# A selective-scan kernel: GpSimd's two products of a state made one instruction

## The chip, the cores and the metric

One core of one Trainium2 chip runs the whole program. The metric is the device time of one execution in microseconds (us), as the median of several runs. Engines are called PE (TensorE), DVE (VectorE), ACT (ScalarE), POOL (GpSimd) and SP (SyncE, which issues the DMAs).

## The reference

The input is x of 2 batches x 1024 positions x 128 features. Four blocks are added to it in turn, each on a layer-normalised copy: a Mamba block, a feed-forward block (FFN) with a sine in it, an attention block, and the FFN again. The change is in the Mamba block's selective scan. With 256 inner channels e and 16 states n it computes

```
dA = exp(delta[e] * A[e, n])
h  = dA * h + (delta[e] * u[e]) * B[n]      # over the 1024 positions
y[e] = sum over n of h[e, n] * C[n]
```

and later `y = (y + u * D) * silu(z)` and a projection back to 128 features. The sum of h * C over the states is what the change touches.

## The kernel before

The channels are two halves of 128 (`EH = 2`, index h), one channel on each partition. The positions go in chunks of 512 (`CH`): chunks q = 0 and 1 are batch 0, q = 2 and 3 batch 1. In a chunk the 16 states are taken one after the other. Numbered through, there are 64 states: 0 to 15 in chunk 0, 16 to 31 in chunk 1, 32 to 47 in chunk 2, 48 to 63 in chunk 3. Each engine has its own list of instructions, written out by hand, and runs it strictly in order; semaphores tie the lists together. For one state these steps are made:

- PE spreads the row B[n] over the 128 partitions by a matmul into a PSUM bank (`b_row`, line 1307). There is one such bank, so the row of a state is made when the row before has been used.
- DVE multiplies it with delta * u of each half into `dbu` (`drive`, line 948), two instructions. For every fourth state (r = 3) POOL makes the second half instead, two states ahead (line 510, behind the products of r = 1, from rows that a DMA spread).
- ACT writes exp(delta * A) of each half into PSUM (`decays`, line 663), behind the scan of the state before.
- DVE scans along the 512 positions, one instruction for each half, into `hs` (`scan`, line 965). `hs`, `dbu` and `prod` have 4 slots (`SLOTS`), two for each state, so a slot is used again two states later, and a scan waits until POOL has made the product that read the slot.
- POOL multiplies `hs` by the row C[n], which a DMA has spread over the partitions (`c_all`), into `prod` (`products`, line 505): one instruction for each half.
- PE adds the product to y by a matmul with the identity (`y_sum`, line 1313): two PE instructions for each half. PE does this for a state within its step for the next one.

DVE's list is: the drives of state n+1, the scans of state n, then side work. PE's list for state n is: the B row of n+2, which waits for the drives of n+1; the sums of state n-1, which wait for its products; then side work. ACT's list is: the decays of state n, then side work. The side work is other stages of the program, dealt out over the states by the table `BESIDE` in batch 0 (the convolution, the x, z, dt and B/C projections of the later chunks, their copies out of PSUM by ACT, layer norms on DVE). In batch 1 it is the attention of batch 0: `scores` (line 1410), DVE's `row_max` (line 1061), softmax on ACT, transposes (line 1421) and `p_v` (line 1430). At the end of a chunk DVE's `gate` (line 984) waits for all sums of the chunk. After chunk 1 two groups of the FFN follow, after chunk 3 four more, then the attention of batch 1 and the last two groups of the FFN. In an FFN group PE's `up` (line 1363) is followed by ACT, by DVE's `minus_part` (line 1014), ACT's sine, and DVE's `quantum` and `relu` (lines 1022, 1028).

Single steps that the prediction names: `norm_step` on DVE (lines 835 and 859), `variance` (line 830), `b3_rest` (line 918), and POOL's `delta_u` (line 531) and `add_b2` (line 517, whose second operand is one row read four times).

Of the kernel before, what the change touches and what calls it, by code (L numbers as in the profile page):

```python
# [13 lines left out]
ALU = mybir.AluOpType  # L14
# [5 lines left out]
P = 128  # L20
BATCH, SEQ, D = 2, 1024, 128
TILES = SEQ // P
E, NST, RANK, KCONV = 256, 16, 64, 4
EH = E // P
F = 512
FC = F // P
CH = 512
# [3 lines left out]
SLOTS = 4  # L31
STEPS = NST * EH
NPT = 4
# [125 lines left out]
def build(nc, hidden, norm_w, w_in, conv_w, w_x, w_dt, b_dt, a_log, d_param, w_out,  # L159
          w_q, w_k, w_v, w1, b1, phases, q_real, q_imag, w2, b2, out):  # L160
    with ExitStack() as ctx:
        def sb(name, shape, dt=F32):
            return ctx.enter_context(nc.sbuf_tensor(name, shape, dt))

        def sem(name):
            return ctx.enter_context(nc.semaphore(name))
# [58 lines left out]
        c_all = sb("c_all", [P, NST, CH])  # L225
        dbu = sb("dbu", [P, SLOTS, CH])
        hs = sb("hs", [P, SLOTS, CH])
        b_rows = sb("b_rows", [P, NST // NPT, CH])
        prod = sb("prod", [P, SLOTS, CH])
# [69 lines left out]
        c_loaded = sem("c_loaded")  # L299
# [5 lines left out]
        h_ready = sem("h_ready")  # L305
        prod_ready = sem("prod_ready")
        y_added = sem("y_added")
# [39 lines left out]
        def is0(v):  # L347
            return isinstance(v, int) and v == 0
# [10 lines left out]
        def flat(ap):  # L359
            return ap.rearrange("p a t -> p (a t)")  # L360
# [78 lines left out]
        def _(pool):  # L439
            chain = Chain(pool, pool_chain)  # L440
            g = nc.gpsimd
# [50 lines left out]
            def products(q, i, r):  # L492

                k = i * (2 * NPT) + (q * STEPS + 2 * r)
                c_row = flat(c_all[:, bass.ds(i * NPT + r, 1), :])
                for h in range(EH):
                    if h == 0 and r % 2 == 0:
                        pool.wait_ge(c_loaded, i * 32 + (16 * (q * NST // 2 + r // 2 + 1)))
                    pool.wait_ge(h_ready, k + (h + 1))
                    if not (q == 0 and is0(i) and r < 2):  # L500
                        pool.wait_ge(y_added, k + (h + 1 - SLOTS))
                    if not isinstance(i, int):
                        pool.nop(nofuse=True)
                    sl = (2 * r + h) % SLOTS
                    g.tensor_tensor(prod[:, sl, :], hs[:, sl, :], c_row, ALU.mult).then_inc(prod_ready, 1)  # L505
                if r == 1:
                    b, c = q // NCH, q % NCH
                    pool.wait_ge(b_loaded, 16 * (q + 1))
                    pool.wait_ge(du_ready, q + 1)
                    g.tensor_tensor(dbu[:, SLOTS - 1, :], b_rows[:, i, :], du[:, b, 1, c * CH:(c + 1) * CH], ALU.mult)\  # L510
                        .then_inc(pool_dbu_ready, 1)
# [26 lines left out]
            for q in range(NCH):  # L538
                for n in range(NST):
                    products(q, n // NPT, n % NPT)  # L540
                    beside(NST * q + n)
# [5 lines left out]
            for m in range(2 * NST):  # L547
                products(NCH + m // NST, m % NST // NPT, m % NPT)
                if m == 5:
                    delta_u(NCH + 1)  # L550
                if m == 26:
                    normalise(4)
# [1030 lines left out]
```

## Time and profile before

| | us |
|---|---|
| median of 3 runs | 467.49 (466.95 to 469.21) |
| the profiled execution | 466.86 |
| its span, first to last instruction | 465.1 |
| DVE busy in the span | 378.2 (81%) |
| PE busy in the span | 377.9 (81%) |
| POOL busy in the span | 258.5 (56%) |
| ACT busy in the span | 254.6 (55%) |
| POOL's 128 products of line 505 | 163.2 |

The profile is of one execution. Start times are counted from the first instruction. A row of the timeline gives the start, the length, the engine, the line of the kernel, the operation, what is written and read, and the number of instructions that the row merges; in brackets stands the idle time ahead of it and what ended that. "issue" is idle time for which the profile shows no releaser.

### The profile page before, as it was taken

To read this page: it belongs to the slowest core of one execution; us is meant where nothing else is said; L and a number is where in the kernel's file an instruction comes from. 1 tells how busy PE (TensorE), PEld (TensorE's weight loads), DVE (VectorE), ACT (ScalarE), POOL (GpSimd) and SP (SyncE) were. 2 spreads that over 40 slices of the span, in tenths; PEclk is the share of its full clock that TensorE was granted. 3 is DMA by queue.
4 is the path that set the end of the run, shared out by engine and by line. 5 is a ranking of instruction groups with operands and counts; after the bars stand their busy time and mean duration, and the time that the engine had idled before them with its cause. 6 is when DMAs were issued, how large, how long until landed. Compare 5 with 4: busy or idle time off the path is not lost. (4 is left out here: it accounts for less than half of the span.)

```text
span 465.1 us, 4869 instructions
## 1 busy us (share of the span) xinstructions
PE 377.9 (81%) x1392; PEld 217.3 (47%) x1392; DVE 378.2 (81%) x645; ACT 254.6 (55%) x443; POOL 258.5 (56%) x259
## 2 busy tenths in 40 slices
PE   1959979978884995778799959998978877799794
PEld 0414434433431444554355425653646564577663
DVE  5989989997896998698999996999965983456465
ACT  2265678544556476554656643554565773434472
POOL 4818857765594992158777863778653505000530
PEclk9979979998899898779999988998999999999987
DMA  6235413460041233001212240000000000000001
GB/s 188 66 105 165 144 49 138 136 177 5 0 134 52 91 99 90 1 0 47 90 45 92 86 95 1 1 1 0 2 0 0 24 0 23 1 1 1 0 1 46
DMA packets 18027, 25.54 MB, mean 55 GB/s; under 512 B 2192, under 2 KB 7120, under 8 KB 18000
## 3 DMA queue, kind: packets, MB, share of 16 engines
q1 hardware_dynamic: 18000, 25.23, 17.9%
q8 instruction: 11, 0.18, 0.2%
q14 instruction: 16, 0.13, 0.1%
HBM read 23.92 MB, written 1.31 MB: 54 GB/s over the span
## 5 line engine op out<-in xcount | busy, mean ns | idle before, releaser
L505 POOL TENSOR_TENSOR prod<-hs,c_all 128x512 f32<-128x512 f32 x128 | 163.2, 1298 | 81.5 <-DVE hs L965 61.2
L1313 PE MATMUL ps<-prod,ident 128*128 128x512 f32 x256 | 131.6, 637 | 7.3 <-DVE y L984 6.2
L663 ACT ACTIVATE ps<-delta,a_sb 128x512 f32<-128x512 f32 x128 | 87.9, 691 | 73.7 <-DVE hs L965 73.1
L965 DVE TENSOR_TENSOR_SCAN hs<-ps,state,dbu 128x512 f32<-128x512 f32 x64 | 78.2, 1264 | 8.2 <-issue 7.7
L965 DVE TENSOR_TENSOR_SCAN hs<-ps,dbu 128x512 f32<-128x512 f32 x64 | 74.3, 1205 | 6.1 <-ACT ps L663 2.8
L1313 PEld LDWEIGHTS ps<-prod,ident 128*128 128x128 f32 x256 | 51.0, 202 | 57.8 <-issue 40.5
L948 DVE TENSOR_TENSOR dbu<-ps,du 128x512 f32<-128x512 f32 x112 | 72.0, 678 | 4.0 <-PE ps L1307 3.1
L456 POOL TENSOR_TENSOR rstd<-var_eps,minus_half 128x4 f32<-128x4 f32 (+1 forms) x15 | 16.8, 1121 | 98.2 <-DVE var_eps L830 93.7
L1307 PE MATMUL ps<-b,bsel 96*128 96x512 bf16 x64 | 26.1, 408 | 34.6 <-DVE dbu L948 32.6
L1377 PE MATMUL ps<-w_sb,u 128*128 128x128 f32 x256 | 40.5, 308 | 14.1 <-DVE u L1028 14.0
L1377 PEld LDWEIGHTS ps<-w_sb,u 128*128 128x128 f32 x256 | 36.9, 217 | 25.4 <-DVE u L1028 21.5
L1363 PE MATMUL ps<-xnT,w_sb 128*128 128x512 f32 x64 | 37.2, 680 | 7.2 <-ACT xnT L585 4.2
L1022 DVE SCALAR_TENSOR_TENSOR u<-delta,coef,ps 128x512 f32<-128x512 f32 x32 | 23.8, 745 | 14.4 <-ACT delta L694 14.0
L1430 PEld LDWEIGHTS ps<-ebuf,delta 128*128 128x128 f32 x256 | 30.9, 192 | 8.6 <-issue 8.6
L1061 DVE TENSOR_REDUCE mx<-ps 128x1 f32<-128x1024 f32 x16 | 19.4, 1212 | 17.7 <-PE ps L1410 17.7
L1272 PE MATMUL ps<-xnT,wconv 128*128 128x512 f32 x64 | 33.0, 649 | 0.7 <-ACT xnT L585 0.7
L1430 PE MATMUL ps<-ebuf,delta 128*128 128x128 f32 x256 | 31.3, 275 | 2.0 <-issue 2.0
L1410 PE MATMUL ps<-du 128*128 128x512 f32 x64 | 32.4, 630 | 0.7 <-ACT du L585 0.7
L1307 PEld LDWEIGHTS ps<-b,bsel 96*128 96x128 bf16 x64 | 6.3, 99 | 56.1 <-DVE dbu L948 49.6
L717 ACT ACTIVATE zs<-ps,negm 128x1024 f32<-128x1024 f32 x16 | 17.8, 1117 | 24.7 <-DVE negm L1063 24.7
L1014 DVE SCALAR_TENSOR_TENSOR s2buf<-s2buf,sbuf_ 128x512 f32<-128x512 f32 x32 | 24.4, 761 | 8.0 <-ACT s2buf L690 8.0
L694 ACT ACTIVATE delta<-s2buf 128x512 f32<-128x512 f32 x32 | 20.1, 629 | 17.4 <-DVE s2buf L1014 17.4
(123 smaller groups left out, 515.0 us busy)
## 6 DMA issues: line engine op xcount, KB each, us to landing
c_all<-bc_scratch SPq DMA_DIRECT2D x32, 512.0 KB, 3.7
b_rows<-bc_scratch SPq DMA_DIRECT2D x4, 1024.0 KB, 8.4
out_dram<-x_tok SPq DMA_DIRECT2D x4, 256.0 KB, 2.3
x_tok<-ttn_a_hidden_states_dram SPq DMA_DIRECT2D x2, 256.0 KB, 3.3
hs<-in_L_attn_a_conv_w_dram SPq DMA_DIRECT2D x1, 512.0 KB, 5.1
x_tok<-ttn_a_hidden_states_dram SPq DMA_DIRECT2D x1, 512.0 KB, 4.2
w_sb<-in_L_ffn_W_dram SPq DMA_DIRECT2D x2, 256.0 KB, 3.8
win_sb<-in_L_attn_a_W_in_dram SPq DMA_DIRECT2D x1, 256.0 KB, 4.2
```

Source lines behind the costliest of these rows:

```text
L505: g.tensor_tensor(prod[:, sl, :], hs[:, sl, :], c_row, ALU.mult).then_inc(prod_ready, 1)
L663: s.activation(ps[:, DA + h, :], delta[:, b, h, c * CH:(c + 1) * CH], ACT.Exp, scale=a_sb[:, h, bass.ds(i * NPT + r, 1)]).then_inc(dA_read ...
L948: v_.tensor_tensor(dbu[:, (2 * r + h) % SLOTS, :], ps[:, BB, :], du[:, b, h, c * CH:(c + 1) * CH], ALU.mult)\
L965: v_.tensor_tensor_scan(hs[:, sl, :], ps[:, DA + h, :], dbu[:, sl, :], initial, ALU.mult, ALU.add)\
L1014: v_.scalar_tensor_tensor(part[:, sl, :], whole[:, sl, :], ROUND, turn[:, sl, :], ALU.subtract, ALU.subtract)\
L1272: ins = mm(ps[:, bank, :], wconv_v[:, tap, h, :], xnT[:, b, tap + c * CH:tap + (c + 1) * CH], start=(tap == 0), stop=(tap == KCONV - 1))
L1307: mm(ps[:, BB, :], flat(bsel[:, bass.ds(i * NPT + r, 1), :]), b3[:, b, c * CH:(c + 1) * CH], start=True, stop=True).then_inc(B_ready, 1)
L1313: mm(ps[:, YY + h, :], ident[:, :], prod[:, (2 * r + h) % SLOTS, :], start=is0(i) and r == 0, stop=True, skip_group_check=True).then_inc(y ...
L1363: mm(ps[:, UP[(U - first) % 3], :], w1_v[:, U % FC, :], xT_of(b)[:, cols(h)], start=True, stop=True).then_inc(hid_in_psum, 1)
L1377: ins = mm(ps[:, SUM[g_ % 2], i * D:(i + 1) * D], act_sb[:, U % SLOTS, i * P:(i + 1) * P], w2_sb[:, f, :], start=(f == 0 and i == 0), stop ...
L1410: ins = mm(ps[:, bank + t, :], kt, qT(b)[:, t * CH:(t + 1) * CH], start=True, stop=True)
L1430: ins = mm(ps[:, bank, 0:D], pT[:, par, i, :], vt[:, i, :], start=(i == 0), stop=(i == TILES - 1))
```

## The change

POOL's two instructions for a state become one over both halves: 128 partitions x (2 x 512) elements. The C row is one operand with a broadcast over the two halves. It waits for both scans and, for the slots of `prod`, for both sums of two states before; its end raises `prod_ready` by 2 at once. No other engine's list is changed.

```diff
-                c_row = flat(c_all[:, bass.ds(i * NPT + r, 1), :])
-                for h in range(EH):
-                    if h == 0 and r % 2 == 0:
-                        pool.wait_ge(c_loaded, i * 32 + (16 * (q * NST // 2 + r // 2 + 1)))
-                    pool.wait_ge(h_ready, k + (h + 1))
-                    if not (q == 0 and is0(i) and r < 2):
-                        pool.wait_ge(y_added, k + (h + 1 - SLOTS))
-                    if not isinstance(i, int):
-                        pool.nop(nofuse=True)
-                    sl = (2 * r + h) % SLOTS
-                    g.tensor_tensor(prod[:, sl, :], hs[:, sl, :], c_row, ALU.mult).then_inc(prod_ready, 1)
+                c_row = c_all[:, i * NPT + r:i * NPT + r + 1, :].to_broadcast([P, EH, CH])
+                if r % 2 == 0:
+                    pool.wait_ge(c_loaded, i * 32 + (16 * (q * NST // 2 + r // 2 + 1)))
+                pool.wait_ge(h_ready, k + EH)
+                if not (q == 0 and is0(i) and r < 2):
+                    pool.wait_ge(y_added, k + (EH - SLOTS))
+                sl = 2 * r % SLOTS
+                g.tensor_tensor(prod[:, sl:sl + EH, :], hs[:, sl:sl + EH, :], c_row, ALU.mult).then_inc(prod_ready, EH)
```

## Rows read from the trace of the kernel before

**Rows 1.** Busy time by engine, 31 to 170 us: PE, PEld, DVE, ACT, POOL.

```profile
31.00:170.00 139.00, 117.90 (x279) 51.75 (x280) 125.87 (x171) 83.29 (x148) 99.16 (x81) 0.91 0.31 100
```

**Rows 2.** Groups of POOL's instructions by line and shape: busy, mean ns, idle before.

```profile
L505 POOL TENSOR_TENSOR prod<-hs,c_all 128x512 f32<-128x512 f32 x128 | 163.2, 1298 | 81.5 <-DVE hs L965 61.2 <-PE ps L1313 13.9 <-issue 4.9
...
L531 POOL TENSOR_TENSOR du<-delta,u 128x1024 f32<-128x1024 f32 x2 | 4.7, 2358 | 0.0
```

**Rows 3.** Timeline of POOL from 341 us: two additions of the repeated b2 row.

```profile
341.43 2.50 POOL L517 TENSOR_TENSOR x_tok<-x_tok,b_sb 128x512 f32<-128x512 f32 x2
```

**Rows 4.** Waits: who waited for whom, us in total, times, longest.

```profile
DVE dbu L948 <- PE ps L1307: 3.1, 5, 0.7
```

**Rows 5.** Timeline around the products of state 34 (PE, ACT, DVE).

```profile
217.85 1.88 PE L1313 MATMUL ps<-prod,ident 128*128 128x512 f32 x4
219.56 1.05 PE L1404 MATMUL ps<-wv_sb,xnT 128*128 128x128 f32 x8
...
220.66 0.59 ACT L585 COPY ebuf<-ps 128x512 f32<-128x512 f32 x1 [2.46 <-PE ps L1404]
...
214.05 2.34 DVE L965 TENSOR_TENSOR_SCAN hs<-ps,dbu 128x512 f32<-128x512 f32 x2 [2.26 <-ACT ps L663]
...
221.92 2.34 DVE L965 TENSOR_TENSOR_SCAN hs<-ps,dbu 128x512 f32<-128x512 f32 x2 [0.93 <-DVE dbu L948]
```

**Rows 6.** Timeline around the products of states 37 and 38 (PE, DVE, POOL).

```profile
235.28 1.88 PE L1313 MATMUL ps<-prod,ident 128*128 128x512 f32 x4
...
238.93 1.21 DVE L1061 TENSOR_REDUCE mx<-ps 128x1 f32<-128x1024 f32 x1
...
226.65 2.48 POOL L505 TENSOR_TENSOR prod<-hs,c_all 128x512 f32<-128x512 f32 x2 [0.87 <-DVE hs L965]
...
230.32 2.35 POOL L531 TENSOR_TENSOR du<-delta,u 128x1024 f32<-128x1024 f32 x1
```

**Rows 7.** Timeline around the products of state 25 (POOL, PE).

```profile
148.36 2.94 POOL L505 TENSOR_TENSOR prod<-hs,c_all 128x512 f32<-128x512 f32 x2 [4.66 <-DVE hs L965]
...
151.35 3.62 PE L1313 MATMUL ps<-prod,ident 128*128 128x512 f32 x4
```

**Rows 8.** Timeline at the crossing from chunk 2 to chunk 3 (PE, DVE).

```profile
259.08 2.35 PE L1313 MATMUL ps<-prod,ident 128*128 128x512 f32 x4 [0.36 <-POOL prod L505]
261.27 1.88 PE L1410 MATMUL ps<-du 128*128 128x512 f32 x4
...
264.95 1.95 PE L1430 MATMUL ps<-ebuf,delta 128*128 128x128 f32 x16
266.73 0.38 PE L1307 MATMUL ps<-b,bsel 96*128 96x512 bf16 x1
...
256.47 2.33 DVE L965 TENSOR_TENSOR_SCAN hs<-ps,dbu 128x512 f32<-128x512 f32 x2
...
267.15 1.29 DVE L948 TENSOR_TENSOR dbu<-ps,du 128x512 f32<-128x512 f32 x2 [0.68 <-PE ps L1307]
```

**Rows 9.** Timeline of DVE at the end of chunk 1.

```profile
162.12 2.45 DVE L965 TENSOR_TENSOR_SCAN hs<-ps,state,dbu 128x512 f32<-128x512 f32 x2
...
169.78 1.64 DVE L1014 SCALAR_TENSOR_TENSOR s2buf<-s2buf,sbuf_ 128x512 f32<-128x512 f32 x1
```

**Rows 10.** The costliest groups of the page, line 1014: busy, mean ns, idle before.

```profile
L1014 DVE SCALAR_TENSOR_TENSOR s2buf<-s2buf,sbuf_ 128x512 f32<-128x512 f32 x32 | 24.4, 761 | 8.0 <-ACT s2buf L690 8.0
```

**Rows 11.** Timeline of POOL and DVE: operations that read and write SBUF alone.

```profile
55.80 2.50 POOL L505 TENSOR_TENSOR prod<-hs,c_all 128x512 f32<-128x512 f32 x2
...
56.14 3.84 DVE L859 TENSOR_SCALAR xn<-x_tok,mv,rstd 128x128 f32<-128x128 f32 x8
...
72.86 1.76 DVE L918 TENSOR_TENSOR b_rest<-xdb,b 96x512 f32<-96x512 f32 x1
...
316.78 0.20 DVE L830 TENSOR_SCALAR var_eps<-mv 128x4 f32<-128x4 f32 x1
```

**Rows 12.** Timeline of PE at the B row of state 8.

```profile
61.17 0.61 PE L1307 MATMUL ps<-b,bsel 96*128 96x512 bf16 x1 [3.11 <-DVE dbu L948]
```

## The prediction

> **What bounds the kernel now.** I read the busy times by stage first: in 31 to 170 us, batch 0's scan, DVE is busy 125.87 of 139 us and PE 117.90, POOL 99.16 [rows 1]. So DVE sets the pace, PE runs close behind it, and POOL has room. The groups of POOL's instructions say the same: in front of its 128 products it sits idle 81.5 us, most of it waiting for DVE's scans [rows 2]. Time saved on POOL itself is therefore worth nothing while the scan loop keeps its pace; only *when* its products end can matter. Next I read the waits for DVE's side: its drives wait for PE's B row at only 5 places, 3.1 us in all [rows 4]. These, and places where ACT waits for PE, are where lateness of PE becomes lateness of DVE. Last I went through the timeline of each engine in the two scan stages, state by state, asking when PE begins the sums of a state against when the new instruction could end.
>
> **The new instruction.** How long it is has two bounds. Below: POOL's multiplication of 128x1024 takes 2.36 [rows 2]. Above: two products in a row take 2.50, and two additions that repeat a row also 2.50, so a repeated operand costs nothing that shows [rows 2, 3]. I take 2.36, the row of the same shape; 2.50 adds 0.14 to each term below. It starts when the second scan is done, about 0.09 later (the gap that the products keep from a scan), so both halves are ready 2.45 us behind the second scan. Today a product takes about 1.27, the first half starts behind the first scan, some 1.15 earlier, so the first half is there about 0.2 behind the second scan and the second half about 1.4. **The first half comes about 2.2 us later, the second about 1.0.** PE needs the two halves one after the other, 0.86 each (its sums of a state take 1.71 from start to next start [rows 5]).
>
> **What costs nothing.** The 64 instructions, waits and signals removed come out of POOL's idle time [rows 2]. DVE's scan two states later needs the slot: for state 34 the pair ends at 216.39 + 2.45 = 218.84 and the scan of state 36 starts at 221.92 [rows 5], 3 us of cover; states whose pair follows POOL's `dbu` keep about 1.5. SP's loads of C rows wait for the products of the chunk before, 16 states ahead. ACT waits for no product. Where PE begins the sums more than 2.45 behind the second scan, in about 40 of the 64 states, nothing changes. Cover gone, PE waits, and in its list stand the side work and the next B row.
>
> **Where PE's wait reaches DVE.** State 34 in full: its scans end at 214.05 + 2.34 = 216.39, the pair at 218.84; PE began the sums at 217.85, so +1.0. Behind them stands the V projection (219.56), whose copy ACT already awaits (220.66), then the decays of state 36, whose scan DVE already awaits, 0.93 idle [rows 5]. Nothing is left to absorb it: **+1.0**.
> State 38: products of 37 begin at 226.65, so the new pair at about 227.77, to 230.13; `dbu` 1.27, `delta_u` 2.35, then the pair of 38 to 236.1, where PE began its sums at 235.28. Scores follow at once and DVE's row maximum starts the moment they end (238.93) [rows 6]: **+0.8**.
> State 25: products end at 151.30 today and PE begins at 151.35. The new pair ends at 148.36 + 1.18 + 2.36 + 0.44 (what today's 2.94 has over 2.50, a DVE operation on the port) = 152.34 [rows 7]: +1.0, and ACT's z copies and then a B row that DVE awaits come behind. State 19 is the same, damped to 0.6 by a smaller wait behind it. Together **+1.6**.
> Crossing of chunks 2 and 3: scans of state 45 end at 258.80, the pair at 261.25; PE began at 259.08. Sums to 262.96, scores (today 261.27) 1.72 to 264.68, a B row 0.4, the sums of 46 1.72 to 266.8, the product of probabilities and V 1.78 to 268.6, then the B row that stands at 266.73 and that DVE awaits with 0.68 idle [rows 8]: **+1.8**. The crossing of chunks 0 and 1 has two waits of this kind and less PE work: **+0.9**.
> End of chunk 1: four scans stand without drives between them, so POOL is the late one. Scans of state 29 end at 164.57, its pair at 167.0, `dbu` 168.3, the pair of 30 at 170.65, of 31 at 173.0. Today line 1014 starts at 169.78 and ends at 171.42, where it takes 0.76 in the mean [rows 9, 10]; it waits for the POOL instruction in progress, then takes 0.55. New end 173.6, +2.2; the gate behind it follows with **+2.0**. At the end of chunk 3 PE is the late one anyway: **+0.25**.
> Sum of this part: 1.0 + 0.8 + 1.6 + 1.8 + 0.9 + 2.0 + 0.25 = 8.35.
>
> **Where DVE waits for the longer instruction itself.** Operations of DVE with SBUF alone at both ends stretch when POOL runs: line 918 takes 1.76, line 859's eight 3.84, line 1014's one 1.64 against a mean of 0.76, and each ends just behind the end of a product [rows 9 to 11]. Scans and drives, which read PSUM, don't. So a held operation waits for the rest of one POOL instruction, and that becomes up to 2.36 - 1.27 = 1.1 longer. Line 859: its second operation meets the pair of state 6, +0.9; DVE has idle time of its own behind it, but PE's B row of state 8 waits for the drive (3.11 idle [rows 12]), and the B/C projection, its copy and ACT's decays follow: +0.9. Line 918 at 72.86: +0.65. Line 830 twice in chunk 3, today with 0.2 just at the end of a product [rows 11]: +1.0 each. Line 835 early in chunk 0: +0.5. Sum **4.05**.
> That an operation waits for the whole of the instruction is seen here for 1.27 us products. The Trainium skill, SBUF — State Buffer, section "SBUF: two separate sides", states that the port pair which DVE and GpSimd share is an exclusive lock for the whole instruction, whichever starts first, which speaks against a longer GpSimd instruction. By that rule the sum is as above; were a held operation let in after half the pair, this part would be nil and the sum 8.35.
>
> **The sum.** 8.35 + 4.05 = 12.4 on the profiled execution's 466.86 gives 479.3; that execution is 0.63 under the median of 467.49, so I put the forecast at **479**. Bounds: nothing of the second part and half of the first gives 471; 2.50 a pair at some 13 places (+1.8) and a further late place or two of 1 us give 483.
>
> **Rivals.**
> *Absorbed.* PE's list has idle time at many B rows, where it waits for DVE ([rows 12] is one), and the new waits only move it forward. For it: 40 of 64 states have cover. Against it: the places above are those where ACT or DVE already waits for PE. It would give 467 to 469, chance 0.09.
> *Only PE's waits count.* A held DVE operation that comes right behind a scan reaches the port before POOL, so the second part is nil: 466.9 + 8.35 = 475. It stands inside the range; chance 0.17 within slower.
> *Faster, through DVE's side operations.* Today a product is always in progress when the second scan ends; after the change POOL is idle then, 0.09 us long, and an operation behind the scan goes first. Priced by the stretched ones: line 918 back from 1.76 to about 0.7, line 859 from 3.84 to about 2.1, and one or two like them, some -3 us: 464. It decides the sign only if PE's waits are absorbed too, since they alone cost 8. Chance 0.03.
> *The pair is no single 2.4 us instruction*: the repeated row makes it slow, say 1.42 a half as in a stretched product. Then each of 13 places costs 0.4 to 0.5 more, 485. Against it stand the two additions with a repeated row [rows 3]. Chance 0.05.
>
> **How the numbers follow.** The forecast has 0.66, the rivals 0.09, 0.17, 0.03 and 0.05. A difference under 0.5% (2.3 us) can't be told from none, so faster is 0.03, same 0.09, slower 0.88. The range from 470.5 to 484 leaves out *absorbed*, *faster* and about half of the last.
>
> **What would show it.** POOL's line 505 with 64 instructions of about 2.36, begun 0.1 behind the second scan. PE idle ahead of line 1313 with "POOL prod" as the releaser at states 34 to 36, 45 and 29 to 31, where today it has next to none; the scan of state 36 with 1.9 idle ahead of it, and the B row at the crossing into chunk 3 some 1.8 later against the scans of state 45. Line 1014 at the end of chunk 1 waiting for the last pair. Behind 345 us, where no product is left, lengths as before. The prediction is wrong if these waits show and DVE's idle time in 31 to 337 us has not grown, or if the pair takes over 2.6.

## The result and the profile after

The changed kernel takes **480.51 us** (median of 6 runs, 479.6 to 481.08), the kernel before 467.88 on the same chips (6 runs, 466.62 to 469.21): a ratio of 1.0269, 95% interval 1.0245 to 1.0293. It is slower by 12.6 us; 479.0 was forecast, in a range of 470.5 to 484. The profiled execution is one of 481.08, with a span of 479.3, 14.2 more than the span before. Behind the change, line numbers are 3 lower (505 is 502, 1313 is 1310, 948 is 945, 1028 is 1025).

The total also moves with the clock that TensorE is granted. The kernel before ran in 462.0 to 464.1 us at a mean granted clock of 0.953, and in 465.3 to 470.6 at 0.928 to 0.943, and one test kernel below (the last two pairs alone) has two runs at 463 to 465 (0.946 to 0.953) and four at 473 to 475 (0.911 to 0.915). So causes are read from single places of the timeline, and totals serve as a second witness. A single place carries the clock too where 1.2 GHz was granted just ahead of it; it is put down to the pair where the kernels with the pair there show it and those without it don't.

First POOL itself: the groups of its instructions by line and shape (busy, mean ns, idle before and what ended it), changed kernel.

```profile
L502 POOL TENSOR_TENSOR prod<-hs,c_all 128x1024 f32<-128x1024 f32 x64 | 152.9, 2392 | 104.0 <-DVE hs L962 75.1 <-issue 14.3 <-DMA c_all<-bc_scratch 7.4
```

Sixty-four instructions of 2.39 us in the mean. Against [rows 2] POOL's products became 10 us cheaper, and its idle time ahead of them grew from 81.5 to 104.0. The row of C that is read twice costs nothing that shows (line 531, of the same shape, took 2.36).

The waits (in total, times, longest, us) show who pays, changed kernel:

```profile
PE ps L1310 <- POOL prod L502: 16.9, 21, 1.9
...
DVE dbu L945 <- PE ps L1304: 6.6, 7, 1.7
```

PE's sums wait for POOL 21 times, and DVE's drives wait 6.6 us in 7 places for the B row, where [rows 4] has 3.1 in 5. The busy times of the scan part (PE, PEld, DVE, ACT, POOL), 31 to 337 us before and 31 to 348 after, say what that is worth to DVE. Before:

```profile
31.00:337.00 306.00, 259.47 (x821) 134.53 (x822) 278.12 (x405) 173.35 (x314) 207.66 (x179) 0.91 0.22 68
```

After, the same 405 DVE instructions:

```profile
31.00:348.00 317.00, 261.40 (x821) 133.03 (x822) 280.32 (x405) 173.19 (x314) 196.27 (x115) 0.93 0.20 66
```

In 11 us more, DVE is busy 2.2 us longer (held operations) and idle 8.8 us longer (36.7 against 27.9). That is most of the loss, in the two forms that the prediction gave it.

**A late sum.** Timeline around state 34, changed kernel (PE, ACT, DVE, POOL), to be held against [rows 5]:

```profile
225.32 1.98 PE L1310 MATMUL ps<-prod,ident 128*128 128x512 f32 x4 [1.01 <-POOL prod L502]
227.14 1.05 PE L1401 MATMUL ps<-wv_sb,xnT 128*128 128x128 f32 x8
...
228.24 0.58 ACT L582 COPY ebuf<-ps 128x512 f32<-128x512 f32 x1 [3.74 <-PE ps L1401]
...
220.35 2.34 DVE L962 TENSOR_TENSOR_SCAN hs<-ps,dbu 128x512 f32<-128x512 f32 x2 [2.53 <-ACT ps L660]
...
229.50 2.34 DVE L962 TENSOR_TENSOR_SCAN hs<-ps,dbu 128x512 f32<-128x512 f32 x2 [2.21 <-issue]
...
222.92 2.35 POOL L502 TENSOR_TENSOR prod<-hs,c_all 128x1024 f32<-128x1024 f32 x1 [1.98 <-DMA c_all<-bc_scratch]
```

The scans of state 34 end at 220.35 + 2.34 = 222.69, and the pair runs from 222.92 to 225.27 (the row puts its wait down to the DMA, which came in with the second scan and last). PE starts the sums of state 34 at 225.32 after 1.01 idle, 2.63 behind the second scan (1.46 before). The V projection, ACT's copy (2.46 idle before, 3.74 now) and the scan of state 36 (0.93 idle before, 2.21 now) each stand behind it. The scan starts 1.27 later than the steps before it account for.

**The crossing from chunk 2 to 3**, changed kernel (PE, DVE), against [rows 8]:

```profile
269.82 1.98 PE L1310 MATMUL ps<-prod,ident 128*128 128x512 f32 x4 [1.59 <-POOL prod L502]
...
277.07 0.38 PE L1304 MATMUL ps<-b,bsel 96*128 96x512 bf16 x1
...
264.96 2.33 DVE L962 TENSOR_TENSOR_SCAN hs<-ps,dbu 128x512 f32<-128x512 f32 x2
...
277.49 1.29 DVE L945 TENSOR_TENSOR dbu<-ps,du 128x512 f32<-128x512 f32 x2 [1.28 <-PE ps L1304]
```

From the scans of state 45 to the B row that DVE awaits it is 12.11 us now (264.96 to 277.07) and was 10.26 (256.47 to 266.73): 1.85 more.

**Held operations**, changed kernel (DVE, POOL), against [rows 9, 11]:

```profile
73.64 0.68 DVE L915 TENSOR_TENSOR b_rest<-xdb,b 96x512 f32<-96x512 f32 x1
...
325.60 1.32 DVE L827 TENSOR_SCALAR var_eps<-mv 128x4 f32<-128x4 f32 x1
...
324.56 2.35 POOL L502 TENSOR_TENSOR prod<-hs,c_all 128x1024 f32<-128x1024 f32 x1 [0.83 <-PE ps L1310]
...
175.80 1.99 DVE L1011 SCALAR_TENSOR_TENSOR s2buf<-s2buf,sbuf_ 128x512 f32<-128x512 f32 x1 [1.59 <-ACT s2buf L687]
...
172.58 4.66 POOL L502 TENSOR_TENSOR prod<-hs,c_all 128x1024 f32<-128x1024 f32 x2
```

A few numbers per partition (line 827, 0.20 in [rows 11]) take 1.32, since a pair runs until 326.91. Line 1011 ends 0.55 behind the end of the pair of state 31 (177.24). But line 915, at 1.76 in [rows 11], takes 0.68: it comes right behind a scan and finds POOL idle.

**The tail.** From the first of the last scans (334.17 before, 344.93 after) to the end of the span it is 3.46 us longer. Changed kernel (POOL, DVE, PE):

```profile
345.19 4.66 POOL L502 TENSOR_TENSOR prod<-hs,c_all 128x1024 f32<-128x1024 f32 x2 [2.24 <-DVE hs L962]
...
353.62 2.94 POOL L514 TENSOR_TENSOR x_tok<-x_tok,b_sb 128x512 f32<-128x512 f32 x2
...
355.36 1.48 DVE L1025 TENSOR_SCALAR u<-u,b_sb 128x512 f32<-128x512 f32 x1
...
356.90 1.17 PE L1374 MATMUL ps<-w_sb,u 128*128 128x128 f32 x8 [3.02 <-DVE u L1025]
...
364.29 3.77 PE L1360 MATMUL ps<-xnT,w_sb 128*128 128x512 f32 x4 [0.77 <-ACT xnT L582]
```

Kernel before, the same three steps of DVE and PE (its additions of b2 are [rows 3]):

```profile
344.40 0.47 DVE L1028 TENSOR_SCALAR u<-u,b_sb 128x512 f32<-128x512 f32 x1
...
344.92 1.16 PE L1377 MATMUL ps<-w_sb,u 128*128 128x128 f32 x8 [2.04 <-DVE u L1028]
...
351.95 2.08 PE L1363 MATMUL ps<-xnT,w_sb 128*128 128x512 f32 x4 [0.77 <-ACT xnT L585]
```

Two things happen. POOL's last pair ends about a microsecond later against the scans, so do its normalise and its additions of b2. In the kernel before these additions ended at 343.93, ahead of DVE's `relu` (line 1028, 344.40); now they run until 356.56 and cover it (line 1025, 355.36): it takes 1.48 instead of 0.47, and PE's first `down` waits 3.02 instead of 2.04. Then the four `up` matmuls take 3.77 instead of 2.08: the granted clock is at its lower level, 1.2 GHz. Busy times of that stretch, with the granted clock as the third number from the end, changed kernel:

```profile
357.90:368.20 10.30, 9.04 (x28) 6.18 (x27) 4.88 (x16) 3.87 (x6) 0.00 (x0) 0.50 0.00 0
```

Kernel before:

```profile
346.80:350.20 3.40, 3.23 (x13) 2.97 (x14) 3.10 (x9) 1.62 (x3) 0.00 (x0) 0.50 0.00 0
```

It lasts 10.2 us in place of 3.4. The clock fell about a microsecond behind the wait for `relu` in the changed kernel (3.02 idle until 356.90) and about 2 us behind it before (2.04 until 344.92). Over the whole span 1.2 GHz was granted for about as long in both, 66.8 us and 67.0 before: 19.0 behind the last scans in place of 12.4, and less ahead of them.

### The profile page after: what moved, and what is told of

It reads as the page before. It is cut to its first block and busy times, and to the rows that moved or that the text cites. A ratio compares the mean times of both kernels' runs of the same rounds, so it can differ in the third digit from the quotient of the medians.

```text
span 479.3 us, 4775 instructions
## 1 busy us (share of the span) xinstructions
PE 383.6 (80%) x1392; PEld 217.4 (45%) x1392; DVE 382.8 (80%) x645; ACT 254.0 (53%) x443; POOL 247.7 (52%) x195
## 5 line engine op out<-in xcount | busy, mean ns | idle before, releaser
L502 POOL TENSOR_TENSOR prod<-hs,c_all 128x1024 f32<-128x1024 f32 x64 | 152.9, 2392 | 104.0 <-DVE hs L962 75.1
L1310 PEld LDWEIGHTS ps<-prod,ident 128*128 128x128 f32 x256 | 48.4, 199 | 80.7 <-issue 41.0
L1374 PE MATMUL ps<-w_sb,u 128*128 128x128 f32 x256 | 42.7, 320 | 15.7 <-DVE u L1025 15.7
L1374 PEld LDWEIGHTS ps<-w_sb,u 128*128 128x128 f32 x256 | 38.8, 227 | 27.4 <-DVE u L1025 23.9
L1360 PE MATMUL ps<-xnT,w_sb 128*128 128x512 f32 x64 | 38.2, 696 | 6.6 <-ACT xnT L582 3.5
L1011 DVE SCALAR_TENSOR_TENSOR s2buf<-s2buf,sbuf_ 128x512 f32<-128x512 f32 x32 | 25.6, 800 | 10.3 <-ACT s2buf L687 10.3
L1407 PE MATMUL ps<-du 128*128 128x512 f32 x64 | 30.3, 595 | 0.7 <-ACT du L582 0.7
```

What stands on the lines that cost most here:

```text
L502: g.tensor_tensor(prod[:, sl:sl + EH, :], hs[:, sl:sl + EH, :], c_row, ALU.mult).then_inc(prod_ready, EH)
L1011: v_.scalar_tensor_tensor(part[:, sl, :], whole[:, sl, :], ROUND, turn[:, sl, :], ALU.subtract, ALU.subtract)\
L1310: mm(ps[:, YY + h, :], ident[:, :], prod[:, (2 * r + h) % SLOTS, :], start=is0(i) and r == 0, stop=True, skip_group_check=True).then_inc(y ...
L1360: mm(ps[:, UP[(U - first) % 3], :], w1_v[:, U % FC, :], xT_of(b)[:, cols(h)], start=True, stop=True).then_inc(hid_in_psum, 1)
L1374: ins = mm(ps[:, SUM[g_ % 2], i * D:(i + 1) * D], act_sb[:, U % SLOTS, i * P:(i + 1) * P], w2_sb[:, f, :], start=(f == 0 and i == 0), stop ...
L1407: ins = mm(ps[:, bank + t, :], kt, qT(b)[:, t * CH:(t + 1) * CH], start=True, stop=True)
```

## The experiments

Theory: the loss sits at some 17 states, in two kinds. At 11 of them PE's sums begin later and DVE feels it; at 6 a DVE operation between SBUF and SBUF is held by the longer instruction. The rivals: the cost is spread over all 64 pairs (the form itself); only one kind counts; or the single signal, not the later start, does it. "Before" is the kernel before in runs on the same chip.

| kernel | median us (range, runs) | before | ratio, 95% interval |
|---|---|---|---|
| both scans awaited, two products | 477.63 (475.24–478.35, 5) | 468.39 | 1.0247, 1.0147–1.0347 |
| one signal, two products | 465.87 (465.17–469.54, 10) | 468.39 | 0.998, 0.994–1.0021 |
| both of these | 479.16 (476.56–484.42, 4) | 468.39 | 1.0252, 1.0145–1.0359 |
| pair, `variance` as a reduction | 479.59 (478.86–480.91, 4) | 468.39 | 1.0283, 1.0199–1.0367 |
| pair in 17 covered states | 469.59 (465.01–471.36, 12) | 467.53 | 1.0023, 0.9989–1.0057 |
| pair in the 17 named states | 480.47 (478.21–483.59, 6) | 467.53 | 1.0271, 1.022–1.0322 |
| quarters | 466.43 (464.75–469.07, 10) | 467.53 | 1.0011, 0.9976–1.0047 |
| pair in the 11 of late sums | 483.97 (479.97–484.29, 6) | 467.49 | 1.034, 1.0297–1.0384 |
| pair in the 6 of held operations | 470.73 (468.97–472.43, 12) | 467.49 | 1.007, 1.0043–1.0098 |
| pair in the last 2 states | 473.14 (463.08–474.93, 6) | 467.43 | none: see the result |
| pair in all but the last 2 | 476.02 (475.11–478.56, 6) | 467.43 | 1.0198, 1.0159–1.0237 |

Against the expectations below, both scans awaited (472 to 474), the reduction (477.5 to 478.5) and the 11 states (at most 481) came out slower, and one signal (471 to 472) and all but the last 2 (477 to 479.3) faster.

In what follows a step is the shift of a state's first scan against the kernel before, less the shift of the state ahead of it, worked out from DVE's timelines.

**Covered states and named states.** The pair only in the states of a tuple, the two products (behind `else`) elsewhere.

```diff
+                if q * NST + i * NPT + r in PAIRS:
...
+                else:
...
```

17 states where PE begins the sums late enough anyway:

> The one instruction in 17 states alone (4, 7, 8, 15, 16, 18, 20, 26, 32, 39, 40, 43, 47, 48, 50, 54, 60), those where before PE began the sums later than a pair would end, and with nothing of DVE's or POOL's behind them that the prediction named; two products in the 47 others. Theory 'the end of the pair, at certain states': 467 to 469 us, no difference. Rival 'the form, evenly' (each pair costs the same wherever it stands): 17/64 of 12.5 us, +3.3: 471 to 472.

17 states of the prediction's places (2, 5, 6, 9, 13, 14, 19, 25, 29, 30, 31, 34, 37, 38, 45, 58, 61):

> The one instruction in 17 states alone (2, 5, 6, 9, 13, 14, 19, 25, 29, 30, 31, 34, 37, 38, 45, 58, 61), those that the prediction named; two products in the 47 others. Theory 'the end of the pair, at certain states': these hold about 11 of the 12.4 us of the sum: 476 to 480 us. 'The form, evenly': +3.3, 471 to 472, as with the 17 covered states.

The same number of pairs costs 0.2% in the one (an interval that holds zero, and whose upper end of 2.7 us is under the 3.3 of an even cost) and 2.71% in the other, as much as all 64. So the instruction's form costs nothing by itself that shows, and the loss ahead of the tail is made at the places named. That the 17 cost as much as the 64 is chance in part: up to the scan of state 63 their trace is 13.6 us behind the kernel before and then loses 0.7 more, where the changed kernel loses 10.8 and 3.5. One of the differences is the step at state 36, 2.94 in place of 1.27, with 1.2 GHz granted for 3.4 us just ahead of that scan; another is the tail, which is not among the named states.

**The two kinds apart.** The 11 states of late sums (13, 14, 19, 25, 29, 30, 31, 34, 37, 38, 45):

> The one instruction in 11 states alone (13, 14, 19, 25, 29, 30, 31, 34, 37, 38, 45), those where the prediction has PE's sums late, two products in the 53 others. Theory 'late sums and held DVE': the 8.1 us of these places, 475 to 477 us. Theory 'late sums only', which the split pair and the reduce speak for: all of the loss, 478 to 481.

The 6 of held operations (2, 5, 6, 9, 58, 61):

> The one instruction in 6 states alone (2, 5, 6, 9, 58, 61), those where the prediction has DVE waiting for the longer instruction, two products in the 58 others. Theory 'late sums and held DVE': 4 us, 471 to 472.5. Theory 'late sums only': 467 to 469.

The late sums alone cost 16.5 us, more than all 64 pairs: the totals of the two kinds don't add up to the loss. One place tells why. PE at the crossing from chunk 2 to 3, 11 states (line 1324 is 1313 of before):

```profile
272.41 3.57 PE L1324 MATMUL ps<-prod,ident 128*128 128x512 f32 x4 [2.61 <-POOL prod L504]
```

PE waited 2.61 for the pair, and the four sums then took 3.57 at the lower clock, where the changed kernel's took 1.98. So the step at state 48 is 3.44 here and 1.86 there. In the same way the steps at states 22 and 41 are 2.18 and 2.81 here and 1.25 and 1.13 there. With the 17 named states PE waited 2.61 at this place as well, the sums took 1.98 and the step was 1.86. The mechanism is the same in all three; what the clock adds to it is not.

The held operations alone cost 3.2 us (0.7%). The profiled execution, 2.2 us longer than that of the kernel before, has two steps at states 59 and 62, of 1.12 and 0.83, the same as in the changed kernel; the others, one of 0.99 at state 32 among them, cancel to −0.1 up to state 63. Timeline at the first of them (DVE, POOL), 6 states:

```profile
316.67 1.32 DVE L841 TENSOR_SCALAR var_eps<-mv 128x4 f32<-128x4 f32 x1
...
315.62 2.34 POOL L504 TENSOR_TENSOR prod<-hs,c_all 128x1024 f32<-128x1024 f32 x1 [1.92 <-DVE hs L976]
```

The pair ends at 317.96, the operation at 317.99. The four early pairs left nothing: line 859's eight operations took 4.72 in place of 3.84, as the prediction had it, but the scan behind them started no later, and by state 10 the shift was gone.

**The later start and the single signal, apart.** Two products, both behind the second scan:

```diff
-                    pool.wait_ge(h_ready, k + (h + 1))
+                    pool.wait_ge(h_ready, k + EH)
```

> Two products a state as before, but the first also waits for the second scan; each half has its own signal. Theory 'late sums and held DVE': the halves end some 1.35 and 2.6 us behind the second scan, so the sums can end about 1.2 us later than before instead of 1.9 with the changed kernel; the share 1.2/1.9 of the 8.35 us for late sums, 5 us, and nothing for held DVE operations, as the instructions stay 1.27 long: 472 to 474 us. Rival 'held DVE only' (PE's waits are absorbed): 467 to 468.5. Rival 'the form' (the one instruction with the broadcast operand is what costs): 467 to 468.5.

Two products at their old times, one signal for both:

```diff
-                    g.tensor_tensor(prod[:, sl, :], hs[:, sl, :], c_row, ALU.mult).then_inc(prod_ready, 1)
+                    ins = g.tensor_tensor(prod[:, sl, :], hs[:, sl, :], c_row, ALU.mult)
+                ins.then_inc(prod_ready, EH)
```

> Two products a state, each waiting for its own scan as before, but one signal of 2 at the end of the second. Theory 'late sums and held DVE': both halves count as ready 1.4 us behind the second scan, so the sums can end 0.85 us later than before; 0.85/1.9 of 8.35 us: +3.5 to 4, 471 to 472 us. 'Held DVE only' and 'the form': 467 to 468.5, as the instructions and their starts are those of before.

Both edits at once:

> Two products a state that both wait for both scans, one signal of 2 at the end of the second: the change without the long instruction. Theory 'late sums and held DVE': both halves ready 2.6 us behind the second scan, 0.15 later than in the changed kernel, so all of its 8.35 us for late sums and 0.15 at some 13 places, but only little of the 4 us of held DVE operations: 476 to 478 us, 3 to 4 under the changed kernel. 'Held DVE only': 467 to 469. 'The form': 467 to 469. 'Late sums only' (held DVE operations cost nothing on the path): 480 to 482.

The single signal costs far less than expected: the total is that of the kernel before. Timeline of PE and POOL at state 34, one signal:

```profile
218.26 0.39 PE L1308 MATMUL ps<-b,bsel 96*128 96x512 bf16 x1 [1.32 <-DVE dbu L949]
218.59 1.98 PE L1314 MATMUL ps<-prod,ident 128*128 128x512 f32 x4
...
216.04 2.49 POOL L505 TENSOR_TENSOR prod<-hs,c_all 128x512 f32<-128x512 f32 x2 [1.63 <-DVE hs L966]
```

In PE's list the B row stands ahead of the sums, and it waits for drives that DVE makes behind the second scan. By then (218.59) both products are there (218.53), so an earlier first half is of no use. By the timelines of the kernel before, PE began the sums less than 1.4 us behind the second scan, so on the first half alone, at four of the 64 states: 29, 30, 45 and 61. State 45 is the crossing from chunk 2 to 3, and there the signal does cost. PE, one signal:

```profile
261.16 1.98 PE L1314 MATMUL ps<-prod,ident 128*128 128x512 f32 x4 [1.58 <-POOL prod L505]
```

The sums begin 1.50 behind the second scan of state 45 in place of 0.28 [rows 8], and the step at state 48 is 0.85. At the end of chunk 1 the gate ends 6.58 behind the scans of state 31 in place of 5.86. The total doesn't show these two, perhaps because the runs with one signal had the higher mean clock: 0.936 to 0.950, against 0.928 to 0.936 in all but one of the kernel before's.

At the other states the end of the second half counts, and the later start moves that. It costs 2.5% alone (1.5 to 3.5%), though unlike the changed kernel: up to state 63 it had lost 4.6 us, 3.8 more lay behind the last products.

Both edits together missed the 476 to 478 expected, yet the two late `variance` operations are freed. Timeline of the second of them (DVE, POOL), both edits:

```profile
344.04 0.17 DVE L831 TENSOR_SCALAR var_eps<-mv 128x4 f32<-128x4 f32 x1
...
342.84 2.50 POOL L505 TENSOR_TENSOR prod<-hs,c_all 128x512 f32<-128x512 f32 x2 [2.33 <-DVE hs L966]
```

It falls on the seam of the two products and takes 0.17, where the pair held it for 1.23; the steps at states 59 and 62 are −0.03 and 0.00. In chunk 0 an operation of the same kind falls into the second product and is held for 1.11 (0.89 in the changed kernel). So splitting the pair frees an operation only where it comes early enough. The gain went into other steps of this execution: 3.05 in place of 1.13 at state 41, with 1.2 GHz granted for 3.4 us just ahead of that scan, and 1.09 at state 5 and 1.32 in place of 0.28 at state 34, whose causes stay open.

**`variance` off the held path.** In the changed kernel line 827 becomes a reduction over two columns, of which one holds the constant; what is computed stays the same.

```diff
...
-                v_.tensor_scalar(var_eps[:, lo:hi], mv[:, lo:hi, 1], LN_EPS, None, ALU.add).then_inc(var_ready, 1)
+                v_.tensor_reduce(var_eps[:, lo:hi], mv[:, lo:hi, 1:3], AX_X, ALU.add).then_inc(var_ready, 1)
...
```

> The changed kernel, with the layer norms' variance + eps (line 827) made by a reduce over two neighbouring values instead of a tensor_scalar, an operation that should not wait for POOL as the batch-norm statistics don't. In the changed kernel three of these are held, 0.89, 1.32 and 1.23 us instead of 0.17. Theory 'late sums and held DVE': these three fall to about 0.2 and the steps of the scans behind them go, some 2.5 to 3 us: 477.5 to 478.5. 'Late sums only': the rows fall, the time stays at 480 to 481. 'The form': 480 to 481.

The two steps at states 59 and 62 are gone, and the operation takes 0.16 with the pair running. The total hardly moved: other steps grew where 1.2 GHz was granted for 3.4 us just ahead of the scan and was not in the changed kernel (2.94 in place of 0.88 at state 25, 2.83 in place of 1.13 at state 41). The repair is right in its place; a gain of 2 us in the total is not shown.

**Shorter instructions.** The kernel before with each product in two of 256 columns (quarters of a state), the signal behind the second:

```diff
-                    g.tensor_tensor(prod[:, sl, :], hs[:, sl, :], c_row, ALU.mult).then_inc(prod_ready, 1)
+                    for t in range(0, CH, CH // 2):
+                        ins = g.tensor_tensor(prod[:, sl, t:t + CH // 2], hs[:, sl, t:t + CH // 2], c_row[:, t:t + CH // 2], ALU.mult)
+                    ins.then_inc(prod_ready, 1)
```

> Each product of before cut into two instructions of 256 columns, a signal at the end of each half as before. If a held DVE operation waits for the rest of the POOL instruction in progress, as the theory has it, then line 918 at state 9 falls from 1.76 to 1.1 to 1.3 us, line 1014's held one from 1.64 to 1.0 to 1.2; if it waits until POOL's queue has nothing ready, they stay or grow. A half takes about 1.45 us in two pieces, so the products of a state end some 0.3 us later, in front of PE's own turn: time 466 to 469 us.

Timeline of DVE and POOL, quarters (lines 920 and 1016 are 918 and 1014 of before):

```profile
71.22 1.22 DVE L920 TENSOR_TENSOR b_rest<-xdb,b 96x512 f32<-96x512 f32 x1
...
165.15 4.92 DVE L1016 SCALAR_TENSOR_TENSOR s2buf<-s2buf,sbuf_ 128x512 f32<-128x512 f32 x1 [0.24 <-ACT s2buf L692]
...
162.76 5.54 POOL L506 TENSOR_TENSOR prod<-hs,c_all 128x256 f32<-128x256 f32 x8
168.22 1.30 POOL L519 TENSOR_TENSOR x_tok<-x_tok,b_sb 128x512 f32<-128x512 f32 x1
```

Line 918's operation is held less, 1.22 in place of 1.76 [rows 11], as expected of a shorter instruction. Line 1014's is held far longer, 4.92 where 1.0 to 1.2 was expected: POOL had quarters ready one behind the other and then the addition of b2, and all of them went first. That is the other outcome that the expectation names, waiting until POOL's queue has nothing ready. The time is that of the kernel before.

**The tail.** Two kernels for the term that the prediction had too small; the expectations call `relu` the addition of b1. The pair at states 62 and 63 alone:

> The pair only at states 62 and 63, two products elsewhere. Theory A (POOL's list behind the last pair is late, its b2 addition then holds DVE's addition of b1, line 1028 of before): up to the scan of state 63 no shift beyond 0.3 us; the last product ends 3.7 instead of 2.75 behind the start of the last scans; the addition of b1 takes 1.48 instead of 0.47 and the first `down` of PE starts 10.8 instead of 9.58 behind that start; the time is 1.2 above before, and up to 3.5 above if a stretch of 10.2 us at 1.2 GHz comes with it. Theory B (the longer tail of the changed kernel is the clock alone): the addition stays at 0.47, `down` at 9.58, the time within 0.5 of before.

The pair everywhere but there:

> The changed kernel with two products at states 62 and 63 only. Theory A: the steps up to state 63 as in the changed kernel (+9 to +11 in all), the addition of b1 back at 0.47, the first `down` 9.58 behind the start of the last scans, the tail 1.2 shorter than in the changed kernel, and 3.4 shorter if its 10.2 us at 1.2 GHz go too: 477 to 479.3. Theory B: the tail as in the changed kernel, 480.5.

Timeline with the last two pairs alone (DVE, POOL, PE):

```profile
341.15 1.49 DVE L1039 TENSOR_SCALAR u<-u,b_sb 128x512 f32<-128x512 f32 x1
...
339.41 2.94 POOL L528 TENSOR_TENSOR x_tok<-x_tok,b_sb 128x512 f32<-128x512 f32 x2
...
342.69 3.57 PE L1388 MATMUL ps<-w_sb,u 128*128 128x128 f32 x15 [3.05 <-DVE u L1039]
```

Timeline with all pairs but these:

```profile
353.94 0.47 DVE L1039 TENSOR_SCALAR u<-u,b_sb 128x512 f32<-128x512 f32 x1
...
350.97 2.50 POOL L528 TENSOR_TENSOR x_tok<-x_tok,b_sb 128x512 f32<-128x512 f32 x2
...
354.47 1.16 PE L1388 MATMUL ps<-w_sb,u 128*128 128x128 f32 x8 [2.04 <-DVE u L1039]
```

Two pairs at the end are enough to hold `relu` for 1.49 and to make PE wait 3.05; without them both are as before. The first `down` starts 10.8 us behind the start of the very last scan in the first kernel, 9.56 in the second and 9.58 in the kernel before. That is +1.2, and theory A's mechanism. In the second kernel the steps from state 16 on repeat those of the changed kernel within 0.1 us (1.05, 1.25, 0.45, −1.13, 0.88, 1.06, 1.63, 1.28, 1.12, 1.86, 1.13, 0.82), its tail is 0.3 shorter than before's, with 3.4 us at 1.2 GHz at this place, and its time is 4.5 under the changed kernel's. Ahead of state 16 they don't all repeat: the step at state 9 is −0.36 in place of 0.50. The first kernel's expectation of no shift up to state 63 missed (−3.5, at a higher clock), and its total gives no size. That the tail's cost has two parts is shown; why 1.2 GHz lasts 10.2 us is not: it did so with `relu` held (the changed kernel, both scans awaited) and with it not held (17 covered states, 11 states), and lasted 3.4 in two kernels where it was held (both edits, `variance` as a reduction).

## Why the prediction was right, and where it was not

The forecast's sum against the steps of the changed kernel, in us:

| term | forecast | measured |
|---|---|---|
| state 34 (scan of 36) | 1.0 | 1.27 |
| state 38 (scan of 41) | 0.8 | 1.13 |
| states 25 and 19 (scans of 28, 22) | 1.0 + 0.6 | 1.16 + 1.25 |
| crossing 2/3 (scan of 48) | 1.8 | 1.86 |
| crossing 0/1 (scan of 16) | 0.9 | 1.05 |
| end of chunk 1 (scan of 32) | 2.0 | 1.68 |
| line 830 twice (scans of 59, 62) | 2.0 | 1.12 + 0.83 |
| line 835 (scan of 3) | 0.5 | 0.41 |
| line 859 (scan of 9) | 0.9 | 0.50 |
| line 918 (scan of 10) | 0.65 | 0.00 |
| not forecast, to state 63 | – | −1.5 |
| **end of chunk 3 (tail)** | **0.25** | **3.46** |
| sum | 12.4 | 14.2 |

**The new instruction and where it reaches DVE: right.** It is 2.39 us long, and the chain of state 34 came as it was worked out. Six of the seven late sums of the scan lie within 0.35 of their terms. The seventh is state 19: its 0.6, "damped to 0.6 by a smaller wait behind it", was 1.25; nothing damped it.

**"The first half comes about 2.2 us later" was true, and of weight at few places.** At 60 of the 64 states PE began the sums too late to use the first half's earliness. At the crossing from chunk 2 to 3 it did use it: 0.85 of the 1.86 is lost with one signal alone. The terms stand, since each was taken from the pair's end against PE's start.

**Which rows of the table are the pair's.** Each is read from one execution against one. The steps at states 16, 59 and 62 are the same within 0.12 us in every kernel with the long pair (and line 827 as it was) at these places, and 0.01 or less where the kernel before stands there unchanged; so is the step at state 48, but for the 3.44 above. At the end of chunk 1 the gate ends 7.64 behind the scans of state 31 in place of 5.86, which is 1.78 of the 2.0. Two small rows are not shown to be the pair's: line 835's 0.41, as the kernel with the pair in 11 states has 0.35 there without a pair ahead of it, and line 859's 0.50, for the −0.36 above.

**The end of chunk 3 was mis-sized.** "PE is the late one anyway: +0.25" looked at the sums alone, and these are indeed only 0.3 later against the scans (351.13 − 344.93 against 340.07 − 334.17, by PE's timeline). But POOL's own list goes on behind the last product, and its additions of b2 moved onto `relu`, +1.2. The rest lies almost whole in the 1.2 GHz stretch of 10.2 in place of 3.4: from the first `down` to the end of the four `up` it is 11.16 in place of 9.11. Why that stretch was longer is open. The statement "behind 345 us, where no product is left, lengths as before" fell with it.

**Held operations: right in kind, two of four too dear.** Line 830 cost 1.95 of 2.0. Line 918 cost nothing: the rival *faster* had its mechanism right here, and once more at state 24 (−1.13), where the same line is let in first. Line 859 was held (4.47 in place of 3.84; 4.72 with the six pairs alone), but what follows it had slack, and none of it reached the scans in the kernel with six pairs. The rule named for this part, of the Trainium skill, SBUF — State Buffer, section "SBUF: two separate sides", is an exclusive lock, for the whole instruction, to whichever starts first; the trace agrees with line 827's 1.32 and with line 915's 0.68.

**Not forecast** are +0.46 (line 827 held once in chunk 1, 0.89 in place of 0.17; with the reduction in its place the step is −0.26), +0.88 (a late time-step projection at state 25), −1.13 as above, −1.33 (a row maximum at state 51 that waited 3.80 for the scores and now 2.46), and −0.4 of smaller steps. In all these are −1.5. Two of them are not shown to be the pair's. The +0.88 stands in the kernel with quarters too, which has no pair. The −1.33 is the clock's: it is −1.33 to −1.64 in the six kernels that had 3.4 us of 1.2 GHz just ahead of that scan, the changed one and the one with the last two pairs among them, and the latter's instructions up to there are those of the kernel before; in the six that had over 5 us of it, as the kernel before had, it is −0.01 to −0.53.

**The size: near by luck in part.** The terms without the tail came to 12.3 against 12.15, so the sum's miss of 1.8 is the tail's +3.2 less these 1.5, to the rounding, and 1.33 of the 1.5 is no effect of the change. The forecast of 479 is also 0.9 below what its own working gives: 12.4 on the median of 467.49 is 479.9; the 479.3 stands on the profiled execution, which was the faster one.

**Rivals.** *Absorbed* falls by the 17 named states. *Only PE's waits count* falls by the 6 states' 0.7%, though it would have been right for the early half. *The pair is no single 2.4 us instruction* falls by its 2.39 and by the covered states.

## What to carry to other kernels

Before two instructions are merged, put the end of the merged one against the start of its consumer, state by state: here the engine that got cheaper by 10 us had the time anyway, and the end of its work moved 1 us later at the places where another engine was already waiting. Follow the merged engine's list beyond the stage too, to whatever it does next: the work behind the last product moved as well, and onto somebody else's path. When a total has to tell such causes apart, apply the change at the disputed places alone and read the step there, for the total also carries the clock.

## What the runs showed of the hardware

An operation of DVE that POOL keeps out can be passed over by several POOL instructions in a row: 4.92 us in the kernel with quarters, until 0.55 behind the last one's end. It is not always so when they are ready back to back. In the kernel before, the same operation (1.64 [rows 9]) ended 0.55 behind the end of a single product, though the next one followed at once and took 1.74 in place of 1.27; and with both edits `variance` came in at the seam of two products. What decides is open, so cutting an instruction up can free such an operation or keep it out for longer.

TensorE's lower clock comes on top of a wait: the same four sums behind the same wait of 2.61 took 3.57 us in one kernel and 1.98 in another, and the stretch at 1.2 GHz in the tail lasted 3.4 us in some kernels and 10.2 in others. Where such a stretch falls moves a single step by 1 to 2 us: with 3.4 us of it just ahead of the scan of state 41 the step there was 2.81 to 3.05 in three kernels whose products begin later there, and without it 0.91 to 1.13 in three others. What decides where it falls was not found.
